# Layer 0's own rows of the first two groups: from a VectorE addition into the adjacency to a second TensorE product, with x1 in two banks and other orders

## The chip, the cores and the metric

The kernel runs on all 8 cores of one Trainium2 chip. The cores do not talk to each other: each takes 8 of the 64 graphs. A time is the device time of one execution in microseconds (us), that of the slowest core. Five engines are spoken of: TensorE (PE; PEld is its weight load), VectorE (DVE), ScalarE (ACT), GpSimd (POOL) and SyncE (SP, which here only issues DMAs). Each works through its own list of instructions in order, and semaphores tie the lists together.

## The reference, cut to what matters

```python
def _layernorm(x, axis=-1, eps=1e-05): ...

x = x + _L0_gnn_ref(_layernorm(x, axis=-1), adj, eps, W1, b1, W2, b2)
x = x + _L0_ffn_ref(_layernorm(x, axis=-1), ...)     # 8 experts, each with its own W1, W2
x = x + _L1_gnn_ref(_layernorm(x, axis=-1), adj, ...)
x = x + _L1_ffn_ref(_layernorm(x, axis=-1), ...)     # 8 experts

def _L0_gnn_ref(x, adj, eps, W1, b1, W2, b2):
    aggregated = jnp.einsum('bnm,bmd->bnd', adj, x)
    h = (1.0 + eps) * x + aggregated
    h = jax.nn.relu(h @ W1 + b1)
    return h @ W2 + b2
```

x is 64 graphs of 128 nodes and 128 features. The change touches the line of `h`: the term `(1.0 + eps) * x`, a graph's own rows, for the first four graphs of a core.

## The kernel before

A core holds 8 blocks (graphs) of 128x128. In layer 0 they go through in four groups of two blocks (`SIZE` = 2). For each group the steps are, by their names in the tables of the code:

- `stats0` (DVE moments, then the reciprocal root by POOL's power) and `norm0` (DVE): the first layer norm;
- `eye` (DVE, line 646): `(1 + eps)` times the identity is added to the group's adjacency, so that one product gives `adj x + (1 + eps) x`;
- `agg0` (PE, line 889): one product for each block; ACT copies the result out (line 408);
- `hid0` (PE, line 896) and its ReLU on ACT (line 430);
- `x1`: on PE a product of two rows (line 908) brings the bias `b2`, eight half products follow (line 915), and DVE adds the input (line 664). A plain float32 product leaves two records on PE. The bias must come as float32r, which is less exact, so it is split into a high and a low row (`bias` on DVE, lines 652 to 654: three small dependent instructions);
- `stats1`, `norm1`: the second layer norm; `xt0`: PE transposes the result (line 928), ACT and DVE copy it out as a high part (line 408) and a low part (line 671);
- `score0`, `rows0`, `b2mix0`, `b2add0`: the choice of two of eight experts, and their output biases.

Then come the experts. `STEPS` lists 56 of them: 32 for layer 0 (four groups of eight), 24 for layer 1. Step i has its first products `z` (three float32r products a half: lines 850, 851, 854), a Gelu on ACT (line 417), and second products `y` (line 876), which come two steps after the z of the same expert (`LAG` = 2). DVE adds them up (line 582). There are two z banks and three y banks, so the z of a half waits for the Gelu of two halves ago, and a y waits until DVE has taken up the y of three steps ago.

All that is not an expert's own step is put between the expert steps by three tables, `PE_PLACES`, `ACT_PLACES` and `DVE_PLACES` (POOL has a fourth). An entry `(step, n, i, part)` puts step `step` of group n behind expert step i at one of four places; i = -1 is the start, ahead of the first z. The start of PE also holds `warm` steps, products of zeros which nobody reads.

The expert weights come in 12 pieces of 512 columns, by DMAs that SP issues in a fixed order; the first six pieces (for z) are split into a high part by ACT (`split`, line 408) and a low part by DVE (line 788). Two further loads of that queue matter here: `b2_diag`, the experts' output biases in 96 rows, which ACT copies to float32r (step `b2`, tile b_part) and DVE completes (line 734), and `block`, layer 1's adjacency. From that DVE, POOL, PE (`block_turn`) and DVE make `norm_t`, which ACT copies (`block_high`) for layer 1.

## Time and profile before

| | us |
|---|---|
| three executions | 122.88, 123.07, 123.18 |
| median | 123.07 |
| the profiled execution | 123.78 |
| its span on the slowest core (core 3) | 122.0 |
| its spans on the eight cores | 120.6 to 122.0 |
| PE busy | 115.7 (95%) |
| DVE busy | 93.5 (77%) |
| ACT busy | 59.7 (49%) |
| POOL busy | 18.7 (15%) |

A span runs from the first to the last instruction of a core. The execution's own time is 1.78 us longer than the longest span. All stretches below are in us from the start of a core's span. The profiled execution took 0.71 us more than the median of the three.

### The profile page before, as it was taken

What the parts mean: (1) busy time and instruction counts of PE and PEld (TensorE: products, weight loads), DVE (VectorE), ACT (ScalarE), POOL (GpSimd) and SP (SyncE); (2) the same over time, 40 slices, a digit from 0 to 9 for tenths busy, and PEclk for the clock granted to TensorE, in tenths of its full rate; (3) what the DMA queues carried; (4) which work ended last, traced back from release to release, by engine and by line L of the source; (5) the groups of instructions that cost most, each with busy time, mean ns of one, the idle gap of its engine ahead of it and who ended that gap; (6) DMA issues with size and microseconds to landing.
All of it is one profiled execution on the core that took longest, in us unless ns stands there. A gap on an engine that the chain in (4) does not pass through costs nothing.

```text
span 122.0 us, 2668 instructions; the slowest of 8 cores (120.6 to 122.0 us)
## 1 busy us (share of the span) xinstructions
PE 115.7 (95%) x896; PEld 108.8 (89%) x896; DVE 93.5 (77%) x385; ACT 59.7 (49%) x132; POOL 18.7 (15%) x32
## 2 busy tenths in 40 slices
PE   6989995999999999999999999999999999999981
PEld 4667895899999989999999999999899999999970
DVE  0775987689777856969954648999979879998892
ACT  4233457937486553565554845654560251354530
POOL 4322200081230000202000005101330200312000
PEclk9999999999999999999999999999999999999999
DMA  4689999930000000000000000000000000100201
GB/s 107 169 253 285 284 267 418 307 143 2 0 8 0 8 17 0 5 0 11 0 5 0 0 13 13 0 5 7 4 0 8 0 0 10 55 0 0 68 5 43
DMA packets 4953, 7.68 MB, mean 63 GB/s; under 512 B 596, under 2 KB 3052, under 8 KB 4812
## 3 DMA queue, kind: packets, MB, share of 16 engines
q1 hardware_dynamic: 4792, 7.42, 20.1%
q8 instruction: 7, 0.11, 0.4%
q10 hardware_dynamic: 148, 0.10, 0.3%
q14 instruction: 6, 0.05, 0.2%
HBM read 6.79 MB, written 0.52 MB: 60 GB/s over the span
## 4 chain that ended last, share of the span: by engine, by line
PE 73%; DMA 8%; DVE 6%; SPq 6%; issue 2%; ACT 1%; DVEq 0%
PE y L876 32%; PE z L850 9%; DMA b_diag<-in_b_diag 8%; PE z L854 8%; PE z L851 8%; DVE out_r L582 2%; SPq L357 2%; PE pa L999 2%; SPq L354 2%; DVE out_c L582 2%; SPq L353 1%; PE pb L990 1%; PE pa L990 1%; PE pa L915 1%; PE pb L915 1%
## 5 line engine op out<-in xcount | busy, mean ns | idle before, releaser
L417 ACT ACTIVATE hid<-z,tiny 128x256 f32<-128x256 f32 (+1 forms) x88 | 42.8, 492 | 33.6 <-PE z L854 33.3
L876 PE MATMUL y<-stage,hid 128*128 128x128 f32 x384 | 58.4, 276 | 0.5 <-DVE out_c L582 0.3
L876 PEld LDWEIGHTS y<-stage,hid 128*128 128x128 f32 x384 | 51.5, 191 | 1.8 <-issue 1.1
L850 PE MATMUL z<-xt_hi,w_hi 128*128 128x256 f32 (+1 forms) x88 | 33.0, 375 | 1.2 <-ACT hid L417 1.2
L854 PE MATMUL z<-xt_lo,w_hi 128*128 128x256 f32 (+1 forms) x88 | 25.8, 293 | 0.0
L851 PE MATMUL z<-xt_hi,w_lo 128*128 128x256 f32 (+1 forms) x88 | 25.7, 292 | 0.0
L517 POOL TENSOR_TENSOR rstd<-var_eps,pow_half 128x2 f32<-128x2 f32 (+2 forms) x13 | 9.9, 763 | 77.1 <-DVE var_eps L630 77.1
L582 DVE SCALAR_TENSOR_TENSOR x<-y,weights,x 128x128 f32<-128x128 f32 x58 | 17.8, 345 | 3.3 <-PE y L876 2.3
L850 PEld LDWEIGHTS z<-xt_hi,w_hi 128*128 128x128 f32 x88 | 16.9, 192 | 1.7 <-issue 1.4
L851 PEld LDWEIGHTS z<-xt_hi,w_lo 128*128 128x128 f32 x88 | 16.9, 192 | 0.0
L854 PEld LDWEIGHTS z<-xt_lo,w_hi 128*128 128x128 f32 x88 | 16.6, 189 | 0.0
L582 DVE SCALAR_TENSOR_TENSOR out_r<-y,weights,out_r 128x128 f32<-128x128 f32 x48 | 13.7, 343 | 0.3
L1033 PE MATMUL y<-warm 128*128 128x256 bf16 x46 | 8.4, 350 | 1.1 <-DVE warm L820 1.1
L1033 PEld LDWEIGHTS y<-warm 128*128 128x128 bf16 x46 | 5.5, 124 | 2.7 <-DVE warm L820 1.1
L582 DVE SCALAR_TENSOR_TENSOR out_c<-y,weights,out_c 128x128 f32<-128x128 f32 x16 | 4.4, 345 | 0.3 <-PE y L876 0.2
L788 DVE TENSOR_TENSOR w_lo<-stage,w_hi 128x512 fp32r<-128x512 f32 x6 | 4.1, 685 | 0.0
L671 DVE TENSOR_TENSOR xt_lo<-pc,xt_hi 128x384 fp32r<-128x384 f32 (+1 forms) x3 | 1.5, 510 | 3.2 <-ACT xt_hi L408 3.2
L408 ACT ACTIVATE w_hi<-stage 128x512 fp32r<-128x512 f32 x6 | 3.7, 623 | 0.0
L529 POOL TENSOR_TENSOR power<-pow_base,exponent 128x3 f32<-128x3 f32 (+1 forms) x3 | 2.4, 812 | 8.0 <-DVE exponent L693 8.0
L625 DVE BATCH_NORM_STATS2 stats<-x_in 128x6 f32<-128x128 f32 x8 | 1.9, 278 | 2.2 <-DMA x_in<-in_x 2.2
L628 DVE BATCH_NORM_AGGREGATE mean_var<-stats 128x2 f32<-128x6 f32 x26 | 3.2, 166 | 0.5
L636 DVE TENSOR_SCALAR normed<-x_in,mean_var,rstd 128x128 f32<-128x128 f32 x8 | 2.4, 344 | 1.2 <-POOL rstd L517 1.2
(187 smaller groups left out, 144.4 us busy)
## 6 DMA issues: line engine op xcount, KB each, us to landing
stage<-in_e_w SPq DMA_DIRECT2D x12, 256.0 KB, 9.0
late_in<-in_late SPq DMA_DIRECT2D x1, 1408.0 KB, 13.4
x_in<-in_x SPq DMA_DIRECT2D x4, 128.0 KB, 4.3
adj<-in_adj SPq DMA_DIRECT2D x4, 128.0 KB, 5.2
b_diag<-in_b_diag SPq DMA_DIRECT2D x1, 384.0 KB, 10.1
out_rest<-out_r SPq DMA_DIRECT2D x2, 192.0 KB, 2.3
g_w<-in_g_w SPq DMA_DIRECT2D x2, 128.0 KB, 4.4
block<-in_block SPq DMA_DIRECT2D x1, 256.0 KB, 9.9
```

What stands on the lines that cost most here:

```text
L354: sp.dma_start(flat(adj[:, gs(n), :]), a["adj"][n]).then_inc(adj_loaded[n], 16)
L408: return nc.scalar.activation(dst, src, ACT.Copy)
L417: nc.scalar.activation(hid[:, q % HID_RING, 0:w], z[q % Z_RING][:, 0:w], ACT.Gelu, bias=bias)\
L517: nc.gpsimd.tensor_tensor(rstd[k][:, at], var_eps[k][:, at], pow_half[:, 0:at.stop - at.start], ALU.pow)\
L582: return V.scalar_tensor_tensor(out=to, in0=y_bank(i, part)[rows, j * P:(j + 1) * P], scalar=weights[kind][rows, n, 0, j, e:e + 1], in1=sr ...
L628: V.bn_aggr(mean_var[k][:, b, :], stats[k][:, b, :]).then_inc(ln[k]["moments"], 1)
L788: V.tensor_tensor(w_lo[:, at], stage[:, i, :], w_hi[:, at].bitcast(F32), ALU.subtract)\
L850: mm(dst, w_hi[:, cols], xt_hi[kind][:, span], start=True, stop=False)
L851: mm(dst, w_lo[:, cols], xt_hi[kind][:, span], start=False, stop=False)
L854: mm(dst, w_hi[:, cols], xt_lo[kind][:, span], start=False, stop=True).then_inc(s["z_ready"], 1)
L876: last = mm(y_bank(i, part)[:, j * P:(j + 1) * P], hid[:, q % HID_RING, j * P:(j + 1) * P], stage[:, piece, at:at + P], start=(c == 0), st ...
L1033: mm(y[1][:, 0:2 * P], warm[:, 0:P], warm[:, :], start=True, stop=True)
```

## The change

Four things are changed.

1. For the first two groups (`BY_PRODUCT` = 2) the adjacency stays as it was loaded. DVE makes once `eps_eye`, 128x128, the identity times `1 + eps`, and `agg0` adds to each block's product a second one, of the normed block with `eps_eye`, in the same bank. Groups 2 and 3 keep the addition into the adjacency.
2. The bias row takes one DVE instruction in place of three: the host gives signs (+1, -1) and the rows (0, b2), so that `sign * high + row` gives the high row and the low row at once.
3. x1 of group 0 goes to two banks, those of y0 and y2, one block in each. Their bias products (`bias`) stand ahead of `hid0`, and DVE adds the input block by block. The waits on the layer norms now count blocks, so that a product can begin with the first block of a group.
4. The four tables of places are new from end to end, and the 46 `warm` products are spread over 17 steps.

```diff
+BY_PRODUCT = 2
-WARM = (14, 10, 4) + (2,) * 9
+WARM = (14,) + (2,) * 16
...
 ACT_PLACES = [
...
-    ("hid0", 1, -1, 0), ("split", 1, -1, 0), ("xt0", 0, -1, 0), ("agg0", 2, -1, 0), ("b2", 0, 0, 3),
-    ("rows0", 0, 2, 0), ("split", 2, 2, 2), ("hid0", 2, 2, 3), ("split", 3, 4, 2), ("agg0", 3, 6, 1),
+    ("hid0", 1, -1, 0), ("split", 1, -1, 0), ("xt0", 0, -1, 0), ("agg0", 2, -1, 0), ("split", 2, 0, 3),
+    ("hid0", 2, 1, 3), ("b2", 0, 3, 1), ("rows0", 0, 3, 2), ("xt0", 1, 4, 1), ("split", 3, 4, 1), ("sel", 0, 4, 3),
...
             def norm_apply(k, n):
...
-                    last = V.tensor_scalar(normed[k][:, b, :], src[:, b, :], mean_var[k][:, b, 0:1],
-                                           rstd[k][:, b:b + 1], ALU.subtract, ALU.mult)
-                last.then_inc(ln[k]["normed"], 1)
+                    V.tensor_scalar(normed[k][:, b, :], src[:, b, :], mean_var[k][:, b, 0:1], rstd[k][:, b:b + 1],
+                                    ALU.subtract, ALU.mult).then_inc(ln[k]["normed"], 1)
 
             def adj_eye(n):
                 if n == 0:
...
+                    V.tensor_scalar(eps_eye[:, :], ident[:, :], eps_col[:, 0:1], None, ALU.mult).then_inc(s["eps_done"], 1)
+                    return
+                if n < BY_PRODUCT:
+                    return
...
             def bias_rows(_):
                 dve.wait_ge(s["b2_row_hi"], 1)
-                link = chain(dve, s["b2_row_step"], 0)
-                link(V.tensor_tensor(b2_row_lo[:, :], g0_b2[:, :], b2_row_hi[:, :].bitcast(F32), ALU.subtract))
-                link(V.tensor_scalar(b2_row_lo[:, :], b2_row_lo[:, :], ident[0:2, 1:2], None, ALU.mult))
-                V.scalar_tensor_tensor(out=b2_row[:, :], in0=b2_row_hi[:, :].bitcast(F32), scalar=ident[0:2, 0:1],
-                                       in1=b2_row_lo[:, :], op0=ALU.mult, op1=ALU.add).then_inc(s["b2_row_step"], 1)
+                V.scalar_tensor_tensor(out=b2_row[:, :], in0=b2_row_hi[:, :].bitcast(F32), scalar=sign[0:2, 0:1],
+                                       in1=g0_b2[:, 1, :], op0=ALU.mult, op1=ALU.add).then_inc(s["b2_row_done"], 1)
...
             def x1_add(n):
-                dve.wait_ge(s["x1_ps"], n + 1)
+                if n == 0:
+                    for b in range(SIZE):
+                        dve.wait_ge(s["x1_ps"], b + 1)
+                        V.tensor_tensor(x1[:, b, :], x1_ps(b), x_in[:, b, :], ALU.add).then_inc(s["x1_done"], 1)
+                    return
...
             def agg0(n):
-                pe.wait_ge(ln[0]["normed"], n + 1)
-                pe.wait_ge(s["adj_done"], n + 1)
+                if n < BY_PRODUCT:
+                    pe.wait_ge(adj_loaded[n], 16)
+                    pe.wait_ge(s["eps_done"], 2)
+                else:
+                    pe.wait_ge(s["adj_done"], n + 1 - BY_PRODUCT)
...
-                    last = mm(bank[0][n][:, k * P:(k + 1) * P], normed[0][:, b, :], adj[:, b, :], start=True, stop=True)
+                    pe.wait_ge(ln[0]["normed"], b + 1)
+                    last = mm(bank[0][n][:, k * P:(k + 1) * P], normed[0][:, b, :], adj[:, b, :], start=True,
+                              stop=(n >= BY_PRODUCT))
+                    if n < BY_PRODUCT:
+                        last = mm(bank[0][n][:, k * P:(k + 1) * P], normed[0][:, b, :], eps_eye[:, :], start=False, stop=True)
...
+            def x1_bias(_):
+                pe.wait_ge(s["ones_r_set"], 1)
+                pe.wait_ge(s["b2_row_done"], 1)
+                for b in range(SIZE):
+                    mm(x1_ps(b), ones_r[:, :], b2_row[:, :], start=True, stop=False)
```

PE from the start to the second group's transposes. The names: `warm` products of zeros, `agg0` is `pa<-adj,normed`, `hid0` is `<-agg_t,g_w`, x1 is `<-g_w,hid_t`, its bias `<-b_row,ones_r`. Before:

```order
L1033 MATMUL y<-warm 128x256 x24
L889 MATMUL pa<-adj,normed 128x128 x2
L1033 MATMUL y<-warm 128x256 x4
L896 MATMUL pa<-agg_t,g_w 128x256
L896 MATMUL pb<-agg_t,g_w 128x256
L889 MATMUL pc<-adj,normed 128x128 x2
L908 MATMUL pa<-b_row,ones_r 128x256
L915 MATMUL pa<-g_w,hid_t 128x128 x4
L896 MATMUL pc<-agg_t,g_w 128x256 x2
L1033 MATMUL y<-warm 128x256 x12
```

And after:

```order
L909 MATMUL pa<-adj,normed 128x128
L912 MATMUL pa<-eps_eye,normed 128x128
L1060 MATMUL y<-warm 128x256 x2
L930 MATMUL y<-b_row,ones_r 128x128 x2
L1060 MATMUL y<-warm 128x256 x2
L919 MATMUL pa<-agg_t,g_w 128x256
L919 MATMUL pb<-agg_t,g_w 128x256
L909 MATMUL pc<-adj,normed 128x128
L912 MATMUL pc<-eps_eye,normed 128x128
L941 MATMUL y<-g_w,hid_t 128x128 x4
L919 MATMUL pc<-agg_t,g_w 128x256 x2
L1060 MATMUL y<-warm 128x256 x12
```

The pair of products (lines 909 and 912) stands twice in each place, once for a block; the bias has moved from behind the second group's aggregation to a place ahead of `hid0`.

DVE from the first group's norm to x1's addition. Before:

```order
L636 TENSOR_SCALAR normed<-x_in,mean_var,rstd 128x128 x2
L652 TENSOR_TENSOR b_row_lo<-g_b,b_row_hi 2x128
L653 TENSOR_SCALAR b_row_lo<-b_row_lo,tiny 2x128
L654 SCALAR_TENSOR_TENSOR b_row<-b_row_hi,tiny,b_row_lo 2x128
L625 BN_STATS stats<-x_in 128x6 x2
L628 BN_AGGR mean_var<-stats 128x2 x2
L630 TENSOR_SCALAR var_eps<-mean_var 128x2
L646 SCALAR_TENSOR_TENSOR adj<-tiny,eps_col,adj 128x256
```

And after:

```order
L647 TENSOR_SCALAR normed<-x_in,mean_var,rstd 128x128 x2
L665 SCALAR_TENSOR_TENSOR b_row<-b_row_hi,tiny,g_b 2x128
L636 BN_STATS stats<-x_in 128x6 x2
L639 BN_AGGR mean_var<-stats 128x2 x2
L641 TENSOR_SCALAR var_eps<-mean_var 128x2
L647 TENSOR_SCALAR normed<-x_in,mean_var,rstd 128x128 x2
L660 SCALAR_TENSOR_TENSOR adj<-tiny,eps_col,adj 128x256
```

Two of the three bias instructions are gone ahead of the second group's moments, and so is that group's addition into the adjacency; the one that is left is the third group's.

ACT around the copy of the experts' output biases (`b_part<-b_diag`); `hid<-z` is a Gelu, `w_hi<-stage` a split. Before:

```order
L408 ACTIVATE agg_t<-pb 128x256
L417 ACTIVATE hid<-z,tiny 128x256 x2
L408 ACTIVATE b_part<-b_diag 96x1024
L417 ACTIVATE hid<-z,tiny 128x256 x3
L408 ACTIVATE rows_t<-pa 64x128
```

And after:

```order
L417 ACTIVATE agg_t<-pb 128x256
L426 ACTIVATE hid<-z,tiny 128x256 x2
L417 ACTIVATE w_hi<-stage 128x512
L426 ACTIVATE hid<-z,tiny 128x256 x2
L439 ACTIVATE hid_t<-pb,tiny 128x256 x2
L426 ACTIVATE hid<-z,tiny 128x256 x3
L417 ACTIVATE b_part<-b_diag 96x1024
```

The copy has moved from behind the second Gelu to behind the seventh; a weight split now stands where it stood.

## Rows read from the trace of the kernel before

**Rows 1.** Cores: span from first to last instruction, mean granted clock of TensorE.

```profile
core 3: 122.0 us, clock 1.000
core 4: 120.6 us, clock 0.999
core 5: 121.4 us, clock 1.000
```

**Rows 2.** PE, core 3, order of time: start, us, line, tiles, count [idle before].

```profile
6.15 0.98 PE L889 MATMUL pa<-adj,normed 128*128 128x128 f32 x4
...
7.60 0.70 PE L896 MATMUL pa<-agg_t,g_w 128*128 128x256 f32 x2
8.14 0.59 PE L896 MATMUL pb<-agg_t,g_w 128*128 128x256 f32 x2
9.38 0.71 PE L889 MATMUL pc<-adj,normed 128*128 128x128 f32 x4 [0.64 <-DVE normed L636]
10.02 0.38 PE L908 MATMUL pa<-b_row,ones_r 2*128 2x256 f32 x1
10.33 1.16 PE L915 MATMUL pa<-g_w,hid_t 128*128 128x128 f32 x8
11.32 1.03 PE L896 MATMUL pc<-agg_t,g_w 128*128 128x256 f32 x4
12.19 1.47 PE L1033 MATMUL y<-warm 128*128 128x256 bf16 x12
...
20.35 0.36 PE L850 MATMUL z<-xt_hi,w_hi 128*128 128x256 f32 x1 [1.23 <-ACT hid L417]
```

**Rows 3.** PE, core 4, order of time; core 3's row of 15.92 reads the same.

```profile
15.92 0.36 PE L850 MATMUL z<-xt_hi,w_hi 128*128 128x256 f32 x1
...
18.96 0.31 PE L850 MATMUL z<-xt_hi,w_hi 128*128 128x256 f32 x1
...
19.35 0.61 PE L876 MATMUL y<-stage,hid 128*128 128x128 f32 x4
```

**Rows 4.** ACT, core 3, order of time, around the copy of the biases.

```profile
18.79 1.06 ACT L408 ACTIVATE b_part<-b_diag 96x1024 fp32r<-96x1024 f32 x1 [1.31 <-DMA b_diag<-in_b_diag]
```

**Rows 5.** ACT, core 4, order of time, the same copy.

```profile
17.37 1.05 ACT L408 ACTIVATE b_part<-b_diag 96x1024 fp32r<-96x1024 f32 x1
```

**Rows 6.** DVE, core 3, order of time, the start.

```profile
5.39 0.60 DVE L636 TENSOR_SCALAR normed<-x_in,mean_var,rstd 128x128 f32<-128x128 f32 x2 [0.60 <-POOL rstd L517]
5.90 0.27 DVE L652 TENSOR_TENSOR b_row_lo<-g_b,b_row_hi 2x128 f32<-2x128 f32 x1
...
6.79 0.46 DVE L625 BATCH_NORM_STATS2 stats<-x_in 128x6 f32<-128x128 f32 x2
...
8.72 0.60 DVE L636 TENSOR_SCALAR normed<-x_in,mean_var,rstd 128x128 f32<-128x128 f32 x2 [0.59 <-POOL rstd L517]
...
11.53 0.43 DVE L664 TENSOR_TENSOR x<-pa,x_in 128x256 f32<-128x256 f32 x1 [1.32 <-PE pa L915]
```

**Rows 7.** SP, core 5: the second load of x_in, issued at 2.1 us, to its landing.

```profile
L353 SPq DMA_DIRECT2D x_in<-in_x x1: 429/429/429, 2.1 to 2.1; - x1
...
DMA to landing us min/median/max: 5.0/5.0/5.0
```

**Rows 8.** PE, core 5, order of time: the first z.

```profile
16.37 0.36 PE L850 MATMUL z<-xt_hi,w_hi 128*128 128x256 f32 x1
```

**Rows 9.** Tile norm_t, core 3: durations ns min/median/max, start us.

```profile
L764 DVE TENSOR_TENSOR norm_t<-pb,dinv x1: 680/680/680, 74.5 to 74.5; 128x512 f32<-128x512 f32 x1
L408 ACT ACTIVATE norm_t_hi<-norm_t x1: 620/620/620, 77.9 to 77.9; 128x512 fp32r<-128x512 f32 x1
```

**Rows 10.** The page's costliest groups: operation, count | busy us, mean ns | idle before, releaser.

```profile
L417 ACT ACTIVATE hid<-z,tiny 128x256 f32<-128x256 f32 (+1 forms) x88 | 42.8, 492 | 33.6 <-PE z L854 33.3
```

**Rows 11.** All groups of PE by line: the same columns.

```profile
L961 PE MATMUL pb<-tiny,block_row 128*128 128x128 f32 x4 | 0.6, 272 | 0.0
```

More of the change, by code:

```diff
@@ L77 @@
 PE_PLACES = [
-    ("warm", 0, -1, 0), ("warm", 1, -1, 0), ("agg0", 0, -1, 0), ("warm", 2, -1, 0), ("hid0", 0, -1, 0),
-    ("hid0_end", 0, -1, 0), ("agg0", 1, -1, 0), ("x1", 0, -1, 0), ("hid0", 1, -1, 0), ("warm", 3, -1, 0),
-    ("warm", 4, -1, 0), ("warm", 5, -1, 0), ("warm", 6, -1, 0), ("warm", 7, -1, 0), ("warm", 8, -1, 0),
[10 rows of a table removed]
+    ("warm", 0, -1, 0), ("warm", 1, -1, 0), ("warm", 2, -1, 0), ("warm", 3, -1, 0), ("warm", 4, -1, 0),
+    ("agg0", 0, -1, 0), ("warm", 5, -1, 0), ("bias", 0, -1, 0), ("warm", 6, -1, 0), ("hid0", 0, -1, 0),
+    ("hid0_end", 0, -1, 0), ("agg0", 1, -1, 0), ("x1", 0, -1, 0), ("hid0", 1, -1, 0), ("warm", 7, -1, 0),
+    ("warm", 8, -1, 0), ("warm", 9, -1, 0), ("warm", 10, -1, 0), ("warm", 11, -1, 0), ("warm", 12, -1, 0),
[8 rows of a table added]
+    ("supp", 0, 40, 3), ("b2mix1", 1, 41, 0), ("conv", 0, 41, 3), ("fuse", 0, 43, 0), ("xt2", 0, 46, 0),
+    ("score2", 0, 46, 3), ("rows2", 0, 50, 0), ("b2mix2", 0, 52, 0),
 ]
@@ L93 @@
     ("agg0", 0, -1, 0), ("hid0", 0, -1, 0), ("hid0_end", 0, -1, 0), ("agg0", 1, -1, 0), ("split", 0, -1, 0),
[4 rows of a table removed]
-    ("block_high", 0, 31, 1), ("split", 5, 32, 2), ("rows1", 0, 33, 3), ("block_tok", 0, 35, 2), ("agg1", 0, 37, 0),
-    ("xt1", 1, 37, 2), ("supp_t", 0, 39, 3), ("rows1", 1, 40, 1), ("supp", 0, 40, 2), ("xt2", 0, 44, 0),
-    ("rows2", 0, 49, 3),
[6 rows of a table added]
 ]
 DVE_PLACES = [
[15 rows of a table removed]
+    ("stats0", 0, -1, 0), ("gate", 0, -1, 0), ("eye", 0, -1, 0), ("norm0", 0, -1, 0), ("bias", 0, -1, 0),
[4 rows of a table added]
+    ("split", 3, 3, 3), ("norm0", 3, 4, 2), ("x1", 2, 5, 2), ("fuse_w", 0, 5, 3), ("eye", 3, 5, 3),
[9 rows of a table added]
     ("b2add2", 0, 51, 2),
@@ L500, in _ @@
             act.wait_ge(s["b2_row_loaded"], 16)
[L501 removed]
+            copy(b2_row_hi[:, :], g0_b2[:, 0, :]).then_inc(s["b2_row_hi"], 1)
             run_beside(steps, ACT_BESIDE, -1, 0)
@@ L521, in residual @@
                 at = groups[k][n]
-                pool.wait_ge(ln[norm]["normed"], n + 1)
+                pool.wait_ge(ln[norm]["normed"], at.stop)
                 nc.gpsimd.tensor_tensor(dst[:, at, :], src[:, at, :], normed[norm][:, at, :], ALU.add)\
@@ L613, in norm_stats @@
                     dve.wait_ge(x_loaded[n], 16)
-                if k == 1:
-                    dve.wait_ge(s["x1_done"], n + 1)
+                if k == 1 and n:
+                    dve.wait_ge(s["x1_done"], n + SIZE)
                 if k == 2:
@@ L624, in norm_stats @@
                 for b in range(at.start, at.stop):
+                    if k == 1 and n == 0:
+                        dve.wait_ge(s["x1_done"], b + 1)
                     V.bn_stats(stats[k][:, b, :], src[:, b, :]).then_inc(ln[k]["moments"], 1)
@@ L914, in x1_mm @@
                     for c in range(HALVES):
-                        last = mm(bank[0][n][:, k * P:(k + 1) * P], hid0_t[:, n % 2, c, k * P:(k + 1) * P], g0_w2[:, c, :],
-                                  start=False, stop=(k == SIZE - 1 and c == HALVES - 1))
-                last.then_inc(s["x1_ps"], 1)
+                        last = mm(x1_ps(n * SIZE + k), hid0_t[:, n % 2, c, k * P:(k + 1) * P], g0_w2[:, c, :], start=False,
+                                  stop=(c == HALVES - 1 and (n == 0 or k == SIZE - 1)))
+                    if n == 0 or k == SIZE - 1:
+                        last.then_inc(s["x1_ps"], 1)
             def xt_mm(k, n):
                 norm = (1, 3, 4)[k]
-                pe.wait_ge(ln[norm]["normed"], n + 1)
                 if k == 1:
@@ L927, in xt_mm @@
                 for j in range(BLOCKS[k][n]):
+                    pe.wait_ge(ln[norm]["normed"], groups[k][n].start + j + 1)
                     last = nc.tensor.transpose(bank[k][n][:, j * P:(j + 1) * P], normed[norm][:, groups[k][n].start + j, :],
@@ L1035, in _ @@
             steps = {"warm": keep_warm,
-                     "agg0": agg0, "hid0": hid0, "hid0_end": lambda n: hid0_half(n, 1), "x1": x1_mm,
+                     "agg0": agg0, "hid0": hid0, "hid0_end": lambda n: hid0_half(n, 1), "bias": x1_bias, "x1": x1_mm,
                      "xt0": lambda n: xt_mm(0, n), "xt1": lambda n: xt_mm(1, n), "xt2": lambda n: xt_mm(2, n),
@@ L1095, in layout @@
                 slot_b2[slot + k] = v["L1_gnn_b2"][g]
+    g0_b2 = np.broadcast_to(v["L0_gnn_b2"], (2, 2, P)).copy()
+    g0_b2[0, 1] = 0
     b2_diag = np.zeros((TERMS[1], PACK, E, 2, PACK, P), adj.dtype)
```

34 lines of the change are left out of this document (18 added, 16 removed), and 60 rows, old and new, of tables (ACT_PLACES, DVE_PLACES, PE_PLACES, POOL_PLACES).

## The prediction, made before the changed kernel was run

> **What bounds the kernel now.** Three readings, in this order. First the spans of the cores [rows 1]: they differ by 1.4 us, and the slowest, core 3, makes the time. Then PE in order of time on a fast core and on core 3 [rows 2, 3]. On both the first z starts at 15.92. On core 4 the third expert step's z (line 850) starts at 18.96 and the first y at 19.35. On core 3 the same z starts at 20.35, after 1.23 us of idle that ended with a Gelu, which is 1.39 us later. The spans differ by 122.0 - 120.6 = 1.4. So what follows the stall runs alike on both cores, and nothing later takes it up: PE is the bound from the first z on, and a core's end is the start of its first z, plus 120.6 - 15.92 = 104.7 us, plus what it stalls on the way. Third, ACT [rows 4, 5]: the Gelu was late since the copy of the biases (b_part) stands ahead of it and waited 1.31 us for the load of b_diag on core 3, until 18.79; on core 4 the copy starts at 17.37 with no wait. The difference of the two starts, 1.42, is again the difference of the spans. Core 5 starts its first z at 16.37 [rows 8]; 16.37 + 104.7 = 121.1, and 0.3 of stall makes its 121.4.
>
> So three terms make a core's time: the start of the first z, the stall behind b_diag, and 104.7 us of PE.
>
> **The stall.** The copy moves behind the seventh Gelu, ahead of which one more split of weights and three expert halves on PE stand. On PE the fourth expert step begins two half steps and a y pair later than the z at 18.96; by the cadence from 18.96 to 19.35 for one z, and as much for a y [rows 3], it is about 20.5 on a core of the pace of core 4, and the copy follows its first Gelu at about 21. b_diag landed at 18.79 on core 3, the latest of all. The margin is 2 us, so the whole stall goes: -1.39 on core 3, -0.3 on core 5, 0 on core 4. If a load came 2 us later than here, it would come back.
>
> **The start of the first z.** Here each change has its price; the times are those of core 3.
>
> Second products: four more plain products, two records each, on PE. Eight such records take 11.32 - 10.33 = 0.99 [rows 2], so the two added for a group take 0.44 to 0.5. In `agg0` of group 0 they are on the path (ACT copies only when all are done): +0.45.
>
> Block by block: the first product may begin when the first block is normed. Of the pair of 0.60 [rows 6], which follow each other in 0.26, one takes 0.34, so it begins 0.26 sooner, at 5.89 in place of 6.15. The copy and `hid0` then start at 7.60 - 0.26 + 0.45 = 7.8, if PE is free: the two bias products now stand ahead, with four warm products around them. Before, bias and what followed took 10.33 - 10.02 = 0.31. Two of half the width cost between 0.1 and 0.31 each. Counted from the end of `agg0` this brings `hid0` to between 7.5 and 8.2; I take 8.0, nearer to the upper end, since the fixed part of a small product seems to be most of its price. The four records took 0.98 on core 3; on a core where they take 0.7 it is 7.7. Hence `hid0` starts 0.1 to 0.6 later than before. That is the price of the change at its first place.
>
> Second group: two bias instructions less on DVE put its moments forward from 6.79 to 6.2 [rows 6], since the three took 5.90 to 6.79, 0.3 each. The norm starts 8.72 - 6.79 = 1.93 later than its moments, at 8.13, and the first block is there at 8.5. But PE is done with `hid0` only 1.0 us after it started (7.60, and 8.14 + 0.43 for the second half): at 8.7 to 9.0. So `agg0` of group 1 starts at 8.7 to 9.0 in place of 9.38.
>
> From there to the first z took 15.92 - 9.38 = 6.54, PE's own queue: aggregation and bias 0.95, x1 0.99, `hid0` 0.87, then twelve warm products, x1 of group 1 and the transposes, all in a row. Of this the first term becomes 0.88 (eight records, no bias), and six warm products stand between transposes and z in place of four (twelve take 1.47, so two more 0.24). 6.54 - 0.95 + 0.88 + 0.24 = 6.7. So the first z starts at 15.4 on a core like 4 and 15.7 on core 3: 0.2 to 0.5 sooner.
>
> The x1 addition in two: two DVE instructions of 128 columns take about 0.60 where one of 256 takes 0.43 [rows 6], +0.17. The first begins while PE is still at the second block, which gives back more than that. It costs nothing either way: x1's norm is ready some 0.5 us ahead of PE's queue, which twelve warm products hold. If that cover went, 0.17 would be its price.
>
> The Trainium skill (VectorE: DVE Perf Modes, the section on the TRN2 errata) speaks against such a split: VectorE's instructions on SBUF operands pay a fixed cost each, so that one large tile is better than several small ones. The rows agree on the price of the pair (0.60 against 0.43). By that rule alone the 0.17 would be added to the sum; by the place of the pair, beside PE's queue, it isn't.
>
> What the slowest core gets of it: on core 5 the second load of x_in is issued at 2.1 and lands 5.0 later, at 7.1 [rows 7]. Before, DVE came to it only then anyway. Now the moments wait for it: 7.1 + 1.93 + 0.34 + 0.1 = 9.5, and the first z starts at 9.5 + 6.7 = 16.2 in place of 16.37. The gain is nearly gone there.
>
> **The rest, 104.7 us.** The number of products behind the first z is the same; only their order is new. Costed at nothing, with -0.2 to +0.3 as ends: each half of an expert step gives a waiting copy about 0.8 us, and several copies on ACT now stand ahead of a Gelu with a margin of 0.1 to 0.3. I take +0.05.
>
> **The sum,** against the profiled execution: span 122.0 becomes 16.2 + 104.7 + 0.05 = 120.95, now core 5's (core 3: 15.7 + 104.75 = 120.45). With the 1.78 around the span: 122.7 where it was 123.78. The median, 123.07, is 0.71 below the profiled one, which I read as b_diag landing sooner in the others; the new kernel doesn't wait for it, so little of the 0.71 may be taken off again. I take off 0.1, for loads of x_in that are less late: **122.6**, 0.4% below the median.
>
> **The rivals.**
>
> *The start is gained in full on all cores.* If x_in lands by 6.2 on every core, the slowest starts its z at 15.4 to 15.7: 15.5 + 104.75 + 1.78 = 122.0. For it: core 3 has x_in in time. Against: core 5 hasn't, and the slowest of eight counts.
>
> *The start gives nothing.* Added products and bias are paid at the upper ends (8.2 for `hid0`), or x_in lands later still, and the orders add 0.3: 16.3 + 105.0 + 1.78 = 123.1. That is the stall alone, less new waits. For it: three of the prices are bounds.
>
> *Slower: ACT waits for DVE ahead of a Gelu.* `block_high`, the copy of norm_t, moves from behind the Gelu of expert step 31 to behind the first one of step 18, where `block_turn` of PE and DVE stand too. Before, norm_t was made at 74.5 and copied at 77.9: 2.7 us of slack [rows 9]. Now ACT stands there until PE has turned (four products, 0.6 [rows 11]), DVE has scaled (0.68) and it has copied (0.62), and then does a Gelu (0.49 [rows 10]): 2.4 us, against some 2.5 of PE work until the z that needs that Gelu (three z and three y pairs at some 0.4, as in rows 3, and the turn itself). It decides once DVE comes to it more than 0.1 us late; DVE has a choice of experts shortly before. Late by 1.3 it costs 1.2: 122.6 + 1.2 = 123.8. For it: the thin margin. Against: DVE is busy for 77% only, and PE sets its pace there.
>
> **How the numbers follow.** Forecast (122.3 to 122.9) 0.45, of which 0.30 lies below 122.7; start in full 0.20; start nothing 0.18; slower 0.17, of which 0.02 stays within the bound. A measurement of this kernel can tell some 0.3% from no change, 122.70 to 123.44. So faster 0.50, same 0.35, slower 0.15. The range must leave out no more than 2 in 10: from 121.8, the full start with 0.2 gained in the orders, to 123.6, part of the ACT wait.
>
> **What would show it.** ACT's b_part copy with no wait on any core, and its start no longer in step with the span. The first z at 15.3 to 15.8 on cores with x_in landed by 6.2, near 16.2 on the latest. `hid0` of group 0 later than before by 0.1 to 0.6. The stretch from the first z to the end at 104.5 to 105.0 on all cores. Wrong would be: idle ahead of a z with an ACT release near step 18 or step 3, a DMA as the releaser of ACT's split in its new place, or spans that still spread by over 1 us.

## The result, and the profile after

The changed kernel takes 121.47 us (median of 4 runs, 121.24 to 121.86), the kernel before 123.12 beside it: ratio 0.987, 95% interval [0.984, 0.990]. So it is 1.3% faster. The forecast was 122.6 with 121.8 to 123.6 around it: faster, but by 0.4% only, and the time lies below the range. The profiled execution took 121.25, its slowest span 119.5, so 1.75 lies around the span. The medians here count every execution; the ratios leave out those that took over 1.5% longer than the fastest of the same kernel.

The spans of the cores of the changed kernel, the view of rows 1:

```profile
core 3: 118.9 us, clock 1.000
core 4: 119.2 us, clock 1.000
core 5: 119.5 us, clock 1.000
```

All eight lie between 118.9 and 119.5, where they spread over 1.4 before [rows 1]. Core 3, the slowest before, is the fastest now.

PE of the changed kernel in order of time, core 4 first (as rows 2 and 3), then the first z of core 5 (as rows 8):

```profile
5.78 0.46 PE L909 MATMUL pa<-adj,normed 128*128 128x128 f32 x2 [0.44 <-DVE normed L647]
6.07 0.39 PE L912 MATMUL pa<-eps_eye,normed 128*128 128x128 f32 x2
...
6.74 0.38 PE L1060 MATMUL y<-warm 128*128 128x256 bf16 x2
7.05 0.43 PE L930 MATMUL y<-b_row,ones_r 2*128 2x128 f32 x2
7.42 0.39 PE L1060 MATMUL y<-warm 128*128 128x256 bf16 x2
7.65 0.60 PE L919 MATMUL pa<-agg_t,g_w 128*128 128x256 f32 x2
...
8.77 0.46 PE L909 MATMUL pc<-adj,normed 128*128 128x128 f32 x2
...
15.45 0.37 PE L866 MATMUL z<-xt_hi,w_hi 128*128 128x256 f32 x1
```

```profile
15.74 0.36 PE L866 MATMUL z<-xt_hi,w_hi 128*128 128x256 f32 x1
```

The first z starts at 15.45 on core 4 (15.92 before) and at 15.74 on core 5, which is the latest of the eight (16.37 before). The products of `agg0` with their second ones take 5.78 to 6.74, the two of the bias 7.05 to 7.42.

ACT of core 3, the copy of the biases (as rows 4):

```profile
20.69 1.04 ACT L417 ACTIVATE b_part<-b_diag 96x1024 fp32r<-96x1024 f32 x1
```

It waits for nothing now, on any core. What PE waits for on core 3 from 16.5 us to the end (engine, line, what it waited for: us in total, times, longest):

```profile
PE pb L967 <- DVE xt_lo L687: 0.3, 1, 0.3
```

Before, the same view had PE's wait of 1.2 for ACT's hid on this core and 0.3 of a y for DVE's out_c on all eight.

**Where the time came from.** I call the time from the first z to the end the stretch. It was 104.7 before on core 4, and its stall more on the others. It is 103.7 to 103.8 on all eight cores now. So the slowest span, 122.0, fell by 2.5: from 15.92 + 1.4 of stall + 104.7 (core 3) to 15.74 + 103.75 (core 5). The medians differ by 1.65 only: the profiled execution of before took 0.71 more than its median, that of the changed kernel 0.22 less. I read the 0.71, as in the prediction, as a b_diag that landed later there. It fits that the slowest core takes 121.1 to 121.9 in most later executions of the kernel before, where it took 122.0 here, but none of those has a trace.

Products are the same in number in both stretches, so places in them can be compared one by one. Core 4, us from the first z to the z of that number (88 z in all), from the rows of PE in order of time; the two right columns are kernels of the next section:

| z number | before | changed | new orders, old start | changed, old orders from step 35 |
|---|---|---|---|---|
| 43 | 41.97 | 41.70 | 41.99 | 41.70 |
| 71 | 69.56 | 69.27 | 69.56 | 69.27 |
| 83 | 94.58 | 94.08 | 94.49 | 94.23 |
| 88 | 99.63 | 98.68 | 99.10 | 99.05 |
| end of span | 104.7 | 103.75 | 104.2 | 104.1 |

Of the 0.95 that the stretch lost, 0.3 is gone by z 43, nothing happens to z 71, 0.2 goes between 71 and 83 and 0.45 between 83 and 88. The last piece is one wait. Before and after, PE, core 4, then DVE of before ahead of that wait, and the same addition in copy_late, a kernel of the next section that has the orders of before there:

```profile
115.11 0.68 PE L876 MATMUL y<-stage,hid 128*128 128x128 f32 x4 [0.29 <-DVE out_c L582]
```

```profile
105.80 0.28 PE L967 MATMUL pb<-gate_part,xt_hi 128*128 128x16 f32 x1 [0.26 <-DVE xt_lo L687]
```

```profile
113.90 0.42 DVE L606 TENSOR_TENSOR out_c<-pb,out_c 128x256 f32<-128x256 f32 x1 [0.28 <-DVE out_c L582]
```

```profile
115.62 0.42 DVE L606 TENSOR_TENSOR out_c<-pb,out_c 128x256 f32<-128x256 f32 x1
```

Before, a y near the end waited for DVE's sums (it started 0.57 after the z product ahead of it, where 0.12 is usual). In the changed kernel that wait is gone; another one, for xt_lo, came 10 us sooner.

The wait has two halves. In the kernel before, DVE stands for 0.28 ahead of its addition into out_c at 113.90, on all eight cores, though its own sum, which the row names, has just ended (it follows at once in copy_late, with the same orders there). From z 83 to z 88 the kernel before takes 5.05, copy_late 4.82 and the changed kernel 4.60. So 0.23 of the 0.45 is this pause of DVE, and 0.22 is the order.

### The profile page after: what moved, and what is told of

Same layout as the page of the kernel before. It is cut to its first block, busy times and chain, and to the rows that moved or that the text cites. A ratio compares the mean times of both kernels' runs of the same rounds, so it can differ in the third digit from the quotient of the medians.

```text
span 119.5 us, 2684 instructions; the slowest of 8 cores (118.9 to 119.5 us)
## 1 busy us (share of the span) xinstructions
PE 114.0 (95%) x905; PEld 108.5 (91%) x905; DVE 92.5 (77%) x383; ACT 59.5 (50%) x132; POOL 19.6 (16%) x32
## 3 DMA queue, kind: packets, MB, share of 16 engines
q1 hardware_dynamic: 4792, 7.42, 20.3%
## 4 chain that ended last, share of the span: by engine, by line
PE 87%; DVE 5%; DMA 3%; issue 1%; POOL 1%; DVEq 0%; POOLq 0%
PE y L892 34%; PE z L866 9%; PE z L870 9%; PE z L867 9%; DMA x_in<-in_x 3%; PE y L1060 2%; PE pa L1026 2%; DVE out_r L591 2%; PE pa L919 1%; PE pb L919 1%; PE pb L1017 1%; PE pa L1017 1%; PE pa L909 1%; PE pb L941 1%; PE pa L941 1%
## 5 line engine op out<-in xcount | busy, mean ns | idle before, releaser
L892 PE MATMUL y<-stage,hid 128*128 128x128 f32 x384 | 57.6, 277 | 0.2
L892 PEld LDWEIGHTS y<-stage,hid 128*128 128x128 f32 x384 | 50.5, 191 | 1.3 <-issue 0.6
L526 POOL TENSOR_TENSOR rstd<-var_eps,pow_half 128x2 f32<-128x2 f32 (+2 forms) x13 | 10.6, 817 | 56.1 <-DVE var_eps L641 56.1
L870 PEld LDWEIGHTS z<-xt_lo,w_hi 128*128 128x128 f32 x88 | 16.6, 189 | 0.0
L1060 PE MATMUL y<-warm 128*128 128x256 bf16 x46 | 7.6, 315 | 1.1 <-DVE warm L836 1.1
L1060 PEld LDWEIGHTS y<-warm 128*128 128x128 bf16 x46 | 4.9, 113 | 2.3 <-DVE warm L836 1.1
```

What stands on the lines that cost most here:

```text
L526: nc.gpsimd.tensor_tensor(rstd[k][:, at], var_eps[k][:, at], pow_half[:, 0:at.stop - at.start], ALU.pow)\
L870: mm(dst, w_hi[:, cols], xt_lo[kind][:, span], start=False, stop=True).then_inc(s["z_ready"], 1)
L892: last = mm(y_bank(i, part)[:, j * P:(j + 1) * P], hid[:, q % HID_RING, j * P:(j + 1) * P], stage[:, piece, at:at + P], start=(c == 0), st ...
L1060: mm(y[1][:, 0:2 * P], warm[:, 0:P], warm[:, :], start=True, stop=True)
```

## The experiments

Fourteen runs were made, two of them repeats, beside the kernel before each time. Ratios are to that kernel, with 95% intervals; first z and stretch are from each profile. A change on one line of a table of orders is given as a step's old and new place (expert step, quarter).

| kernel | median us | ratio | slowest first z | stretch |
|---|---|---|---|---|
| copy_late | 124.07 | 1.006 [1.002, 1.009] | 16.5 | 105.8 |
| copy_early | 124.41 | 1.000 [0.995, 1.005] | 15.8 | 104.2 to 105.1, one core 107.7 |
| no_product | 121.57 | 0.982 [0.975, 0.989] | 16.0 | 103.75 |
| warm_eight | 121.16 | 0.980 [0.974, 0.986] | 15.4 | 103.7 |
| orders_only | 122.46 | 0.989 [0.982, 0.995] | 16.5 | 104.2 |
| late_before | 121.75 | 0.983 [0.976, 0.991] | 15.7 | 104.1 |
| few_warm | 121.21 | 0.978 [0.972, 0.985] | 15.4 | 103.95 |
| xt2_sooner | 121.56 | 0.982 [0.975, 0.988] | 16.3 | 103.8 |
| after_again (changed kernel) | 121.68 | 0.985 [0.981, 0.989] | 16.5 | 103.7 |
| best | 121.56 | 0.985 [0.982, 0.989] | 15.1 | 104.5 |
| orders_block | 122.15 | 0.991 [0.987, 0.995] | 16.3 | 103.95 |
| split_late | 121.54 | 0.985 [0.979, 0.991] | 16.3 | 103.7 |
| orders_shift | 122.69 | 0.995 [0.992, 0.998] | 16.6 | 104.35 |
| few_warm_again | 120.98 | 0.981 [0.978, 0.985] | 15.1 | 103.95 |

### 1. The copy of the biases: moved alone, and moved back alone

copy_late, the kernel before with the copy and what hangs on it moved:

```diff
 ACT: ("b2", 0, 0, 3)      -> ("b2", 0, 3, 1)
 DVE: ("b2", 0, 2, 0)      -> ("b2", 0, 3, 1)
 DVE: ("b2add0", 0, 2, 2)  -> ("b2add0", 0, 4, 0)
 PE:  ("b2mix0", 0, 2, 3)  -> ("b2mix0", 0, 5, 0)
```

> The kernel before, with one part of the change alone: the copy of the biases on ACT stands behind the seventh Gelu in place of behind the second, its DVE half, the product b2mix0 and the addition follow it. My three terms: the first z stays at 15.9 to 16.4, the stall goes on every core, the stretch from the first z to the end is 104.7 on all cores. So the spread of the spans falls from 1.4 to 0.5, the slowest span is 16.4 + 104.7 = 121.1, and the time is 0.3 to 0.9 us below the kernel before. Rival: the changed kernel's 103.75 from first z to end comes with the copy's new place; then this one shows 103.8 too and is 1.3 to 1.8 us faster.

The stall went: no core waits for b_diag, and the stretch is the same, 105.8, on all eight. But it is 105.8, not 104.7, and the kernel is slower than before. DVE, core 5, then PE:

```profile
23.48 1.22 DVE L734 TENSOR_TENSOR b_part<-b_diag,b_part 32x1024 fp32r<-32x1024 f32 x1 [0.78 <-ACT b_part L408]
...
28.07 0.68 DVE L788 TENSOR_TENSOR w_lo<-stage,w_hi 128x512 fp32r<-128x512 f32 x1
```

```profile
28.81 0.39 PE L850 MATMUL z<-xt_hi,w_hi 128*128 128x256 f32 x1 [1.03 <-DVE w_lo L788]
```

DVE stands 0.78 us for the late copy, then works 1.22 on its half of it, and the addition waits for PE's late product; the split w_lo that stands behind all of it comes at 28.07, and PE waits 1.03 for it. So the copy's move is worth its stall only together with a new order on DVE. My forecast counted the stall and what is queued on ACT, and nothing that is queued behind the same step on DVE. The real diff has DVE's copy and the split closer up: this w_lo starts at 24.97 on core 4 of the changed kernel, though DVE stands 1.29 for the late copy there too. I take that for what made the move free; no run has it alone.

copy_early, the changed kernel with ACT's copy alone at its old place:

```diff
 ACT: ("b2", 0, 3, 1)      -> ("b2", 0, 0, 3)
```

> The changed kernel, with the copy of the biases on ACT back behind the second Gelu. Theory: the copy would start at about 17.0 without a wait; b_diag lands between 16 and 18.8 by core, so a core stalls by up to 1.8 us less what the queues hold, the spans spread again by 1 us or more, and the slowest is 1.0 to 1.8 us over the changed kernel's, close to the kernel before. Rival: the Gelu behind it has slack enough in the new order; then within 0.3 us of the changed kernel.

ACT and PE, core 4:

```profile
17.74 1.06 ACT L417 ACTIVATE b_part<-b_diag 96x1024 fp32r<-96x1024 f32 x1 [0.75 <-DMA b_diag<-in_b_diag]
```

```profile
19.82 0.36 PE L866 MATMUL z<-xt_hi,w_hi 128*128 128x256 f32 x1 [1.18 <-ACT hid L426]
```

And PE of core 7, whose b_diag came last:

```profile
20.65 0.36 PE L866 MATMUL z<-xt_hi,w_hi 128*128 128x256 f32 x1 [2.24 <-ACT hid L426]
```

PE stands behind ACT on every core again, 0.3 to 1.2 us on seven of them and 2.2 on core 7, and the whole gain of the change is gone (1.000). On core 6 the copy waits for no load (it starts at 17.13) and PE still stands 0.31, so the 1.05 of the copy ahead of a Gelu has a price of its own. On core 7 more is lost than the wait: the granted clock, 1.00 until 21 us, is 0.50 from 22 to 24, the lower of its two levels (1.2 of 2.4 GHz), and 1.00 again from 25. Its stretch is 4.0 longer than in the changed kernel, 2.2 of wait and, by an estimate from the shares of the clock that are missing between 21 and 25 us, 1.7 of that clock; the cores with the shorter waits kept theirs. Five of the other nine executions have a core with the same mean clock, 0.986, and a span of 122.6 us or more. In the four in which no core has it the time is 122.64 to 123.38, where the kernel before takes 123.3, so nearly all of the gain is gone without the clock too. The rival, that the Gelu has slack in the new order, is out. Since everything before the copy is now sooner, the load is waited for longer than it was before. In the new order the copy's place is worth nearly all of the 1.3%.

### 2. The new orders without the new start

orders_only, the kernel before with all four tables of the changed kernel from expert step 0 on, and its own code, products and warm products up to there.

> The kernel before up to the first z (addition to the adjacency, x1 in one bank, its bias in three instructions, its warm products), with all orders of the changed kernel from the first expert step on, the late copy of the biases among them. Theory, from the traces: the orders alone shorten the stretch from the first z to the end to 103.75 (0.95 off) and take the stall away; the first z stays at 15.9 to 16.4. Slowest span 120.1, time 121.8 to 122.0, that is 1.1 to 1.5 us below the kernel before, and 0.3 to 0.6 above the changed one. Rival: the 0.95 hangs on the new start (DVE freed of two additions to the adjacency and of two bias instructions); then the stretch stays at 104.3 or more, with idle of PE on DVE, and the time is within 0.6 us of the kernel before.

It lies between: 1.1% below the kernel before, stretch 104.2 on all cores, slowest first z 16.5. So the orders with the copy's new place carry the larger part of the gain. The intervals of this kernel and the changed one (0.987) overlap; what tells them apart is the traces: the first z, 16.2 in the middle of the eight cores against 15.5, and 0.4 us in the stretch, which neither theory had. The two stretches have the same orders, so their z can be compared one by one: a step of 0.07 at the second z, one of 0.21 at z 40, one of 0.14 at z 73. The one at z 40, core 4, on DVE, ACT and PE:

```profile
52.02 1.12 DVE L580 SCALAR_TENSOR_TENSOR x<-y,weights,x 128x128 f32<-128x128 f32 x4 [0.25 <-issue]
...
53.80 0.69 DVE L762 TENSOR_TENSOR norm_t<-pb,dinv 128x512 f32<-128x512 f32 x1
```

```profile
54.53 0.63 ACT L406 ACTIVATE norm_t_hi<-norm_t 128x512 fp32r<-128x512 f32 x1 [0.99 <-DVE norm_t L762]
```

```profile
55.58 0.38 PE L848 MATMUL z<-xt_hi,w_hi 128*128 128x256 f32 x1
```

DVE pauses for 0.25 us for which no wait accounts, makes norm_t that much later, ACT's copy of it waits and holds the Gelu behind it, and the z at 55.58 starts 1.0 after its forerunner of 54.58 where 0.8 is the cadence. That is the mechanism of my slower rival (ACT waits for DVE at step 18). It is real; it costs 0.2, not 1.2, and it costs nothing in the changed kernel, where the pause isn't there.

orders_block, orders_only with that copy one step later:

```diff
 ACT: ("block_high", 0, 18, 1)  -> ("block_high", 0, 19, 1)
```

> The kernel with the old start and the new orders, with the copy of norm_t on ACT one expert step later (behind the first Gelu of step 19 in place of step 18). In that kernel ACT waited there for DVE's norm_t and the z behind it came 0.2 late, which is my forecast's slower case in small. Theory: the 0.2 goes, the stretch is 104.0 in place of 104.2 on all cores, DVE's pause of 0.25 ahead of its sums at 52 stays. Rival: PE is held there by something else, the stretch stays 104.2.

The stretch is 103.9 to 104.0, the pause stays. The first theory holds.

orders_shift, orders_only with sixteen instructions put ahead on DVE:

```diff
             V.memset(warm[:, :], 0.0).then_inc(s["warm_set"], 1)
+            for k in range(16):
+                V.memset(pad[:, k:k + 1], 0.0)
```

> The kernel with the old start and the new orders, with sixteen memsets of one column put ahead on DVE while it waits for x_in anyway. Theory: the pause of 0.25 ahead of DVE's sums at 52 goes with the number of instructions ahead of it, so it moves sixteen instructions forward, into the 2.1 us in which DVE waits for PE at 48, or elsewhere; then norm_t is in time, the z behind it isn't late, and the stretch is 104.0. Rival: the pause belongs to the work there (a write of the weights ahead of a read, a semaphore); it stays, and the stretch is 104.2.

(`pad` is a tile of its own.) The memsets take 0.37 us in which DVE waits for x_in. DVE of core 4 at the same work, and further on, and PE behind that:

```profile
52.22 1.12 DVE L581 SCALAR_TENSOR_TENSOR x<-y,weights,x 128x128 f32<-128x128 f32 x4
...
110.70 1.64 DVE L581 SCALAR_TENSOR_TENSOR out_r<-y,weights,out_r 128x128 f32<-128x128 f32 x6 [0.22 <-issue]
```

```profile
111.71 0.46 PE L877 MATMUL y<-stage,hid 128*128 128x128 f32 x2 [0.16 <-DVE out_r L581]
```

The pause at 52 is gone, and z 40 is 0.2 sooner. But one of 0.22 stands at 110.70 now, on the other seven cores too, and it makes a y late by 0.3. So a pause goes with a place in DVE's stream of instructions and not with the work there. Which place can be counted. Of all records of DVE in a trace, those of its semaphore instructions with them, the pause of orders_only and orders_block stands ahead of number 188. The one at 110.70 here and the 0.28 at 113.90 of the kernel before both stand ahead of number 444, which is 256 further on. That holds on all eight cores. In copy_late two more records stand ahead of the same addition, and it has no pause. What DVE does in a pause stays open. The stretch came out at 104.35, not at the 104.0 that I expected, since the new place hurts more.

### 3. Is the rest a sum of single places?

late_before, the changed kernel with the tables of before from expert step 35 on.

> The changed kernel with the orders of before from expert step 35 on, on all four engines. Theory: the 0.95 us of the stretch is made of single places, 0.3 up to step 32 and 0.65 behind it; so here the stretch is 104.4, with PE's wait for DVE's sum of out_c near the end back (0.3) and its wait for xt_lo at 105 gone, and the time is 0.5 to 0.7 above the changed kernel. Rival: DVE's lead from the earlier orders removes the wait near the end; then the stretch is 103.9 or less.

Stretch 104.1 on all cores, 0.35 more than the changed kernel where the first theory has 0.65. The wait for xt_lo is gone and a y near the end is late again, but by 0.23 and not by 0.45, and at z 83 only 0.15 have come back. So of the 0.45 only the half that belongs to the order comes back; the other half was DVE's pause at 113.90, which isn't there in this kernel. The theory took all 0.65 for the order's.

xt2_sooner tried to take away the wait for xt_lo:

```diff
 PE:  ("xt2", 0, 46, 0)    -> ("xt2", 0, 45, 3)
 DVE: ("norm4", 0, 45, 1)  -> ("norm4", 0, 44, 3)
```

> The changed kernel with one late place changed: the transposes of the last merge stand a quarter step earlier on PE, ahead of a z, and the norm they need two quarters earlier on DVE, as in the kernel before. Theory: xt_lo is ready sooner and PE's wait of 0.26 for it at 105.8 goes; stretch 103.5, time 0.2 to 0.3 below the changed kernel. Rival: the norm waits for POOL on DVE, which comes late to its sums; then the wait stays or moves to a y, stretch 103.75 to 104.0.

The rival holds: PE now waits 0.36 for the same xt_lo, 103.8. DVE's queue sets when xt_lo is there, not the transposes.

### 4. The start: second products, warm products, POOL

no_product, the changed kernel with the diagonal added to the adjacency on DVE for all groups again:

```diff
-BY_PRODUCT = 2
+BY_PRODUCT = 0
-                    V.tensor_scalar(eps_eye[:, :], ident[:, :], eps_col[:, 0:1], None, ALU.mult).then_inc(s["eps_done"], 1)
-                    return
 DVE: + ("eye", 1, 0, 0) ahead of ("norm0", 1, 0, 0)
```

> The changed kernel without the second products: the diagonal is added to the adjacency on DVE for all four groups, as before; x1 in two banks, the new bias and all orders stay. Theory of my sum: products cost 0.44 on PE ahead of hid0 for group 0 and give 0.2 on DVE, so without them hid0 starts 0.15 to 0.25 sooner, while group 1 is held by its load of x_in on most cores plus 0.48 of addition ahead of the norm: first z between 0.2 sooner and 0.3 later, time within 0.3 us of the changed kernel. Rival: the power on POOL is slower while DVE's addition runs beside it (0.99 against 0.71 us in the two traces); then POOL's first two powers take 0.9 to 1.0 again and the first z is 0.3 to 0.6 later, as is the end.

121.57, as the changed kernel within what runs differ by, first z 14.7 to 16.0 with the landing of x_in. DVE and PE, core 3:

```profile
7.33 0.48 DVE L636 BATCH_NORM_STATS2 stats<-x_in 128x6 f32<-128x128 f32 x2 [1.23 <-DMA x_in<-in_x]
```

```profile
16.00 0.36 PE L864 MATMUL z<-xt_hi,w_hi 128*128 128x256 f32 x1
```

The times can't tell the two kernels apart, but the traces can, once the landing of x_in is taken out. From the start of the second group's moments (line 636) to the first z it is 8.67 here (16.00 - 7.33), and 8.50 to 8.68 on all eight cores. In the two profiles of the changed kernel it is 8.95 to 8.99 on all sixteen. So for the same landing the second products cost 0.3 to 0.45 us at the first z: their price on PE (0.41 more for `agg0`) is larger than what they give on DVE. Core 3's late x_in hid that in the slowest core of this profile. The change that gives the kernel its name costs 0.2 to 0.4%, too little for these ratios to show.

warm_eight has eight warm products in place of twelve ahead of x1 of the second group (two entries of WARM are 0). few_warm has the six between the transposes and the first z at 0 as well:

```diff
-WARM = (14,) + (2,) * 16
+WARM = (14,) + (2,) * 10 + (0,) * 5 + (2,)
```

> The changed kernel with eight in place of twelve warm products between hid0 and x1 of the second group. Theory: this stretch is PE's own queue; four products of 0.12 go, 0.49 us, and the transposes behind x1 find the norm ready at 13.8 where they start at 14.2, so the first z is 0.35 to 0.5 sooner and so is the end. Rival: x1 or the transposes wait for ACT or DVE at once, gain under 0.15; or the granted clock falls below 1.0 early in the span and more than 0.5 is lost.

> The changed kernel without ten of its warm products: eight in place of twelve ahead of x1 of the second group, and none of the six between its transposes and the first z. Theory: the four give 0.3 as measured with eight (hid_t is next); of the six, 0.66 on PE, 0.35 is gained until z waits for ACT's xt_hi (0.85 after the transposes). The first z comes 6.0 us after agg0 of group 1 starts in place of 6.67, the stretch behind it stays 103.75, the time is 0.6 to 0.7 below the changed kernel. Rival: the granted clock falls below 1.0 in the first slices, since PE now waits there, and the first z is no sooner or the stretch is longer.

From `agg0` of group 1 to the first z took 6.67 in the changed kernel; it takes 6.3 to 6.4 with eight and 5.9 to 6.0 with few. The granted clock stays at 1.0 or next to it. With eight the stretch stays at 103.7; with few it gets 0.2 longer, where I had expected it to stay: the third product of the first z (line 870) comes 0.24 behind the second there, for 0.12 in the changed kernel. So few_warm gains 0.5 and not 0.6 to 0.7. PE of few_warm, core 0:

```profile
13.81 0.38 PE L955 MATMUL pa<-tiny,normed 128*128 128x128 f32 x2
14.11 0.68 PE L909 MATMUL pb<-adj,normed 128*128 128x128 f32 x4
14.67 0.39 PE L866 MATMUL z<-xt_hi,w_hi 128*128 128x256 f32 x1
14.89 0.28 PE L867 MATMUL z<-xt_hi,w_lo 128*128 128x256 f32 x1
15.13 0.39 PE L870 MATMUL z<-xt_lo,w_hi 128*128 128x256 f32 x1
```

few_warm ran once more:

> The kernel without the ten warm products once more. First z 5.95 after agg0 of group 1 starts, stretch 103.95 on all cores; 0.4 to 0.5 below the changed kernel, so a ratio to the kernel before of 0.980 to 0.984 where the changed kernel has 0.985 to 0.987. Rival: the loads of x_in and of the weights set the first z on the slowest core, and the ratio is that of the changed kernel.

120.98, ratio 0.981 [0.978, 0.985]. The changed kernel had 0.985 [0.981, 0.989] when it ran again. The intervals overlap; for an equal landing of x_in the profiles give 0.5 less (0.7 at the first z, 0.2 back in the stretch), some 0.4%. Its median is the lowest of all that ran.

> The changed kernel once more, unchanged, to stand beside the other kernels of this call on the same chip. Stretch 103.75 on all cores, first z 15.2 to 15.8, 1.3% below the kernel before.

In that run the first z of core 7 was at 16.48, since its x_in landed late. DVE of core 7:

```profile
7.52 0.49 DVE L636 BATCH_NORM_STATS2 stats<-x_in 128x6 f32<-128x128 f32 x2 [1.34 <-DMA x_in<-in_x]
```

So in both profiles the slowest core is the one whose second load of x_in lands last: 7.5 there, 6.8 in the profile of above, and the first z 8.95 behind it in both.

best adds to few_warm a later place for the last scores:

```diff
 PE:  ("score2", 0, 46, 3)  -> ("score2", 0, 47, 0)
```

> The changed kernel without the ten warm products (as in the run with few of them) and with the product of the last scores behind the z of step 47 in place of ahead of it. Theory: the warm products give 0.7 at the first z and cost 0.2 in the stretch, since the third product of the first z then waits for xt_lo; PE's wait of 0.26 for xt_lo at 105.8 is filled by the z, so the stretch is 103.95 - 0.25 = 103.7. Together 0.6 to 0.9 below the changed kernel of this call, about 120.6. Rival: the scores come later, and DVE's sums behind them bring back the stall of y near the end; then the stretch is 103.9 or more and the gain 0.3 to 0.5.

It isn't the best. PE, core 4:

```profile
105.12 0.44 PE L866 MATMUL z<-xt_hi,w_hi 128*128 128x384 f32 x1 [0.27 <-ACT hid L426]
...
109.91 0.68 PE L892 MATMUL y<-stage,hid 128*128 128x128 f32 x4 [0.36 <-DVE out_r L591]
```

The z that should fill the wait waits itself, for a Gelu, and the scores come later to DVE, so that a y waits 0.36 for its sums. Stretch 104.5: the rival, and more.

split_late takes DVE's split of weights away from beside POOL's power:

```diff
 DVE: ("split", 0, 0, 3)    -> ("split", 0, 1, 1), behind ("norm0", 2)
```

> The changed kernel with one step of DVE moved: the split of the first weights (w_lo, 0.69 us, two operands in SBUF) behind the norms in place of just ahead of POOL's power for x1's norm. In both traces that power takes 1.07 where w_lo starts ahead of it and 0.70 where nothing does. Theory: POOL is held by DVE's instruction; here the power takes 0.70 and x1's norm starts 0.37 sooner after its moments. The first z stays, since PE's own queue of warm products covers it: time within 0.2 of the changed kernel. Rival: the length of the power has to do with something else (its place, its data), and it stays at 1.07.

POOL and DVE, core 4, the changed kernel and then this one:

```profile
11.91 0.68 DVE L804 TENSOR_TENSOR w_lo<-stage,w_hi 128x512 fp32r<-128x512 f32 x1
...
12.08 1.07 POOL L526 TENSOR_TENSOR rstd<-var_eps,pow_half 128x2 f32<-128x2 f32 x1 [1.15 <-DVE var_eps L641]
```

```profile
12.38 0.70 POOL L526 TENSOR_TENSOR rstd<-var_eps,pow_half 128x2 f32<-128x2 f32 x1 [0.83 <-DVE var_eps L641]
...
14.14 0.69 DVE L804 TENSOR_TENSOR w_lo<-stage,w_hi 128x512 fp32r<-128x512 f32 x1
```

1.07 fell to 0.70; the time stayed, as it had to with twelve warm products in front of PE.

## Why the prediction was wrong in size

- **What bounds the kernel** held: first z, stall, stretch. In every run the stretch is the same on all cores within 0.2 once b_diag isn't waited for.
- **The stall** held: gone on all cores, and copy_early brings it back. The argument for it was short of one half, though: what stands behind the copy on DVE could have cost 1.0 (copy_late), and I named no such price.
- **Second products** held: 0.96 for the eight records against 0.55 for four on core 4 before, 0.41 more where I had 0.45. The two bias products took 0.37, within the 0.2 to 0.62 of the sum. What the sum doesn't ask is whether the products pay: no_product has the first z 0.3 to 0.45 sooner for the same landing of x_in.
- **`hid0` of group 0 later by 0.1 to 0.6** held on core 4 (7.65, 7.23 before) and missed on core 3, where it started 0.25 sooner (7.35 against 7.60 in rows 2). The sum lacks a gain: POOL's power takes 0.71 where it took 0.99, since DVE's addition no longer starts ahead of it.
- **`agg0` of group 1 at 8.7 to 9.0, and 6.7 from there to the first z** held on core 4, 8.77 and 6.68, but the first of the two by another path. The sum has PE's `hid0` as the limit and the load of x_in on core 5 only. In the trace DVE waits for the second x_in on seven of the eight cores (0.36 on core 4), and `agg0` follows the moments by 2.27 to 2.28 on those seven; only on core 6 PE comes last.
- **The x1 addition in two, at no cost,** held as far as the runs show: in split_late, core 4, the power behind it is 0.37 shorter, and the first z still comes 8.95 after the moments of the second group.
- **The slowest core at 16.2** missed by 0.46: x_in landed at 6.8 on core 5, not at 7.1 (0.3), and from the moments to the first z it is 8.95 and not 9.1 (0.15), as POOL's second power takes 0.70 where it took 0.86. In after_again x_in landed at 7.5 and the first z came at 16.48. The mechanism is right; for the landing one profile is too few.
- **The rest, 104.7 us, "costed at nothing, with -0.2 to +0.3 as ends"** is the step that failed. It measured 103.75, 1.0 below the 104.75 of my sum, some five times the lower end. I took a new order of the same products for neutral and looked only for waits that it might add. The trace of before held 0.45 us of PE behind DVE's out_c at 115, on every core, and I didn't price it. The new order took away 0.22 of it. The other 0.23 was DVE's pause at 113.90, which moved away with the instructions ahead of it; that no trace of before could have promised, and it was luck. The other 0.5 is in small steps: 0.2 from the order up to z 43 (41.77 in orders_block), 0.1 from the order between z 71 and 83, and 0.2 that came with the new start (0.07 at the second z, 0.14 at z 73). The 0.05 that I had added for new waits makes up the 1.0.
- **The rivals.** The start in full (122.0) was nearest, and its first z of 15.4 to 15.7 nearly came, 15.74 on the slowest core, but it has the stretch at 104.75 too; ACT's wait for DVE at step 18 exists, with 0.2 in orders_only and nothing in the changed kernel.

Sum by measured terms: 15.74 + 103.75 + 1.75 = 121.24, the profiled 121.25.

Open: which instructions make the 0.2 up to z 43 and the 0.14 at z 73, and what DVE does in its pause.

## What to carry to other kernels

Where an engine is the bound for 100 us in a row, price each wait that it still has in the trace of before, the ones of 0.3 us too, whenever the order is written anew, and ask of each whether the order makes it or a pause that the next edit will move. A step that is moved has a queue behind it on each engine that it touches: the biases' copy, moved without a new order of DVE's splits, gave 0.6% of loss where its stall alone promised a gain. Look for what only fills time, too: by the traces, taking out ten warm products ahead of the first z was worth 0.5 us, and the change that names this kernel costs 0.3 to 0.45. And where a load's landing differs by more from run to run than the edit is worth, measure from the landing: the first z alone hid that price.
